# Two-choice mixture of experts in a decoder layer: first 128 slots of each expert in a stage of their own

### What does this kernel compute?

```python
x = x + _L0_attn_ref(_layernorm(x), ...)
x = x + _L0_xattn_ref(_layernorm(x), ctx_512, ctx_512, ...)
x = x + _L0_ffn_ref(_layernorm(x), ...)

def _L0_ffn_ref(hidden_states, wg, fc1_w, fc1_b, fc2_w, fc2_b, ln_gamma, ln_beta):
    ...
    C = k * int(CAP_FACTOR * ((N + E - 1) // E))        # 640 slots an expert
    scores = jax.nn.softmax(x @ wg, axis=-1)
    gates, idx = jax.lax.top_k(scores, k)
    ...
    masks = jax.nn.one_hot(idx, E, dtype=jnp.int32)
    counts = masks.sum(0)
    offsets = jnp.concatenate([jnp.zeros((1, E), jnp.int32), jnp.cumsum(counts, 0)[:-1]], 0)
    loc = jnp.cumsum(masks, 0) - 1 + offsets[None]
    loc_sel = (loc * masks).sum(-1)
    keep = loc_sel < C
    ...
    disp = buf[:E * C].reshape(E, C, D)
    h = jax.nn.silu(jnp.einsum('ecd,ehd->ech', disp, fc1_w) + fc1_b[:, None, :])
    y = jnp.einsum('ech,ehd->ecd', h, fc2_w) + fc2_b[:, None, :]
    combined = jnp.sum(gates[..., None] * ybuf[pos], axis=1)
    res = hidden_states + combined.reshape(B, S, D)
    ...
```

### What does the change do?

In each expert 128 slots become "early" and 512 "late"; the early slots of all experts lie first in `slots_in`. First choices of groups 0 to 2 take the early slots from 0 up, and their second choices those that are left; what doesn't fit goes to the late slots. So second choices of groups 0 to 2 are placed and scattered all at once, after those groups are counted: 12 scatters in slot 88, and the places of group 2 are worked out in slot 86 instead of 90, with its four first-choice scatters. When these 24 have landed, the early rows are loaded, transposed just ahead of the last group's count, and computed (32 up-products of 128 columns, Silu, 32 down-products, bias, scatter of eight result tiles) after the last group's routing has been sent. Then each expert's late rows are computed as before, with 512 columns in one product and four tiles down.

```diff
-HALF = CAP // 2
+LATE = SIZES[-1] * P
+EARLY = CAP - LATE
+EARLY_TOKENS = TOKENS - LATE
+LT = LATE // P
...
+
+
+def places_at(k):
+
+    return G - 2 if k == FIRSTS_SLOT else next(
+        (g for g in range(G) if g != G - 2 and att_at(k, 21) == g), None)
+
+
+def firsts_at(k):
 
 
     found = []
     for g in range(G):
-        first = next(s for s in range(NS * (G + 3)) if att_at(s, 21) == g)
-        for n in range(2 * SIZES[g]):
-            if k == first + (n // 2 if first + GT <= UNITS else 0):
-                found.append((g, n // SIZES[g], n % SIZES[g]))
+        first = next(s for s in range(NS * (G + 3)) if places_at(s) == g)
+        for n in range(SIZES[g]):
+            if k == first + (n // 2 if g < G - 2 else 0):
+                found.append((g, START[g] + n))
     return found
 
 
...
-            def choose(g, r):
...
+                seen = START[G - 1]
+                sl = slice(0, seen)
+                ix2 = ixf[:, 1, sl, 1]
+                keep_second(sl, seen)
+                do(v.tensor_scalar(far[:, sl], aheads[:, sl], EARLY - 0.5, None, ALU.is_gt))
+                do(v.scalar_tensor_tensor(top[:, sl], aheads[:, sl], -float(EARLY), locs[:, 1, sl], ALU.add, ALU.min))
+                link(v.scalar_tensor_tensor(pos[:, 1, sl], ix2, float(EARLY), aheads[:, sl], ALU.mult, ALU.add))
+                link(v.scalar_tensor_tensor(top[:, sl], ix2, float(LATE), top[:, sl], ALU.mult, ALU.subtract))
+                link(v.scalar_tensor_tensor(top[:, sl], top[:, sl], float(LATE0 + LATE - 1), pos[:, 1, sl],
+                                            ALU.add, ALU.subtract))
+                link(v.tensor_tensor(top[:, sl], top[:, sl], far[:, sl], ALU.mult))
+                link(v.tensor_tensor(pos[:, 1, sl], pos[:, 1, sl], top[:, sl], ALU.add))
+                settle(sl, 1)
+                at["seconds"] = n[0]
+                link(v.tensor_scalar_min(taken[:], off[:, seen, 0, :], float(EARLY)))
...
+            def late_spots(g):
...
+                v.wait_ge(dve_done, n[0])
+                for r, base in enumerate((from_low, from_top)):
+                    do(v.tensor_tensor(ahead[:, sl, :] if r else loc[:, 0, sl, :], oh[:, r, sl, :],
+                                       base[:].unsqueeze(1).to_broadcast([P, SIZES[g], 8]), ALU.mult))
+                v.wait_ge(dve_done, n[0])
+                for r, src in enumerate((loc[:, 0, sl, :], ahead[:, sl, :])):
+                    do(v.tensor_reduce(spot[:, r, sl], src, AX.X, ALU.add))
+                v.wait_ge(dve_done, n[0])
...
-                if (g := att_at(k, 21)) is not None:
+                    if g == G - 1:
+                        late_spots(g)
+                if (g := places_at(k)) is not None:
                     places(g)
+                if k == SECONDS_SLOT:
+                    early_seconds()
...
+            v.wait_ge(ld_early, 16)
+            link(v.tensor_tensor(second[:], slot_no[:, 0:1].to_broadcast([P, E2]), off[:, START[G - 1], 0, :],
+                                 ALU.is_ge))
+            link(v.tensor_scalar_mul(second[:], second[:], float(TOKENS)))
+            link(v.tensor_tensor(dest[:, :, 0], xe_early[:, :, P].bitcast(I32), second[:], ALU.add))
+            at["dest_early"] = n[0]
+            link(v.tensor_tensor(firsts[:], off[:, TILES, 0, :], taken[:], ALU.subtract))
+            v.wait_ge(ld_fb, 16)
+            for q in range(EQ):
+                v.wait_ge(dn1_ps, GT * (q + 1))
+                do(v.tensor_tensor(tiles3(yslot[:, q, :]), tiles3(bank[EARLY_BANKS[q]][:]),
+                                   fb_b[:, q * GT:(q + 1) * GT, :], ALU.add))
+                at["yearly", q] = n[0]
...
+            sp.wait_ge(scattered, 16 * 2 * START[G - 1])
+            sp.dma_start(xe_early[:], slots_in[0:LATE0, :].rearrange("(e p) d -> p e d", p=P)).then_inc(ld_early, 16)
...
-                sp.dma_start(xe_tok[:, e % 2, :, :], slots_in[e * CAP:(e + 1) * CAP, :].rearrange(
+                low = LATE0 + e * LATE
+                sp.dma_start(xe_tok[:, e % 2, :, :], slots_in[low:low + LATE, :].rearrange(
                     "(j p) d -> p j d", p=P)).then_inc(ld_xe[e % 2], 16)
...
-                for g, r, j in dispatches_at(k):
-                    if j == 0 and r == 0:
-
-                        if g:
-                            pool.wait_ge(scattered, 16 * 2 * START[g])
-                        else:
-                            pool.wait_ge(zeroed, 16 * (QN + 2 * PG))
-                    if j == 0:
-                        pool.wait_ge(dve_done, at["pos", r, g])
-                    dispatch(r, START[g] + j)
-
-            for q in range(QN):
+                for g, i in firsts_at(k):
...
+                    if i == START[G - 1]:
+                        pool.wait_ge(scattered, 16 * 2 * START[G - 1])
+                        pool.wait_ge(ld_early, 16)
+                    if i == START[g]:
+                        pool.wait_ge(dve_done, at["pos", 0, g])
+                    dispatch(0, i)
+                    if i == TILES - 1:
+                        pool.wait_ge(dve_done, at["pos", 1, g])
+                        for second_of in tiles_of(g):
+                            dispatch(1, second_of)
+                if k == SECONDS_SLOT + 1:
+                    pool.wait_ge(dve_done, at["seconds"])
+                    for i in range(START[G - 1]):
+                        dispatch(1, i)
+
...
+            pool.wait_ge(dve_done, at["dest_early"])
+            for q in range(EQ):
+                pool.wait_ge(dve_done, at["yearly", q])
...
+                    e = q * GT + j
+                    send(q, j, dest[:, e, 0:1])
+            for e in range(E2):
+                pool.wait_ge(dve_done, at["dest", e])
+                for j in range(LT):
+                    pool.wait_ge(dve_done, at["yslot", e * LT + j])
+                    send(e % 2, j, dest[:, e, 1 + j:2 + j])
...
+            for h2 in range(EQ):
+                act.wait_ge(early_ps, h2 + 1)
+                act.activation(xeT_early[:, h2 * GW:(h2 + 1) * GW], bank[B_BANKS[h2]][:], ACT.Copy
+                               ).then_inc(early_T, 1)
+            for e in range(E2):
+                for f in range(FT):
+                    act.wait_ge(up1_ps, e + 1)
+                    act.activation(hid1[:, e, f, :], bank[UP_BANKS[e % 2]][:, f * P:(f + 1) * P], ACT.Silu,
+                                   bias=cols[:, C_FCB + e * FT + f:C_FCB + e * FT + f + 1]).then_inc(hid1_done, 1)
...
-                    act.wait_ge(up2_ps, 2 * FT * (e - 1))
-                act.activation(xeT[:, e % 2, 0:GW], bank[6][:], ACT.Copy).then_inc(xeT_done, 1)
-                act.activation(xeT[:, e % 2, GW:CAP], bank[7][:, 0:CAP - GW], ACT.Copy).then_inc(xeT_done, 1)
+                    act.wait_ge(up2_ps, FT * (e - 1))
+                act.activation(xeT[:, e % 2, :], bank[6 + e % 2][:], ACT.Copy).then_inc(xeT_done, 1)
...
-                    act.activation(hid2[:, e % 2, f, hf * HALF:(hf + 1) * HALF], bank[m % 4][:, 0:HALF],
-                                   ACT.Silu, bias=cols[:, C_FCB + e * FT + f:C_FCB + e * FT + f + 1]
-                                   ).then_inc(hid2_done, 1)
+                    if f == 0:
+                        act.wait_ge(dn1_ps, E2)
+                        if e >= 2:
+                            act.wait_ge(dn2_ps, LT * (e - 1))
+                    act.activation(hid2[:, e % 2, f, 0:LATE], bank[m % 4][:],
+                                   ACT.Silu, bias=cols[:, C_FCB + m:C_FCB + m + 1]).then_inc(hid2_done, 1)
                 if e + 1 < E2:
...
+            def turn_early():
+
+                pe.wait_ge(ld_early, 16)
+                for e in range(E2):
+                    if e % GT == 0:
+                        pe.wait_ge(dve_done, at["h", UNITS - 2 + e // GT])
+                    ins = pe.transpose(bank[B_BANKS[e // GT]][:, e % GT * P:(e % GT + 1) * P],
+                                       xe_early[:, e, 0:P], ident[:])
+                    if e % GT == GT - 1:
+                        ins.then_inc(early_ps, 1)
...
+                if k == EARLY_SLOT:
+                    turn_early()
...
+            def early_down(e):
+                pe.wait_ge(hid1_done, FT * (e + 1))
+                if e == GT:
+                    claim(MIX_BANK, None)
+                for f in range(FT):
+                    ins = pe.matmul(bank[EARLY_BANKS[e // GT]][:, e % GT * P:(e % GT + 1) * P], hid1[:, e, f, :],
+                                    fc2[:, e, f, :], start=(f == 0), stop=(f == FT - 1))
+                ins.then_inc(dn1_ps, 1)
+
+            pe.wait_ge(dve_done, at["acc", G - 1, E1 - 1])
+            for e in range(E2):
+                if e % GT == 0:
+                    pe.wait_ge(early_T, e // GT + 1)
+                for f in range(FT):
+                    if e >= 2 and f == 0:
+                        pe.wait_ge(hid1_done, FT * (e - 1))
```

(179 more changed lines are left out.)

6 lines of the change are left out of this document (removed).

### Where does the old version spend its time?

The page is one execution under the profiler, slowest core; times in us unless marked ns, Lnnn a source line. Parts: engine busy times, 40 slices in busy tenths (PEclk is TensorE's granted clock), DMA queues, the critical chain, the costliest instruction groups (busy, mean ns, idle before and its releaser), DMA issues. The chain is left out here.

```text
span 502.7 us, 5911 instructions
## 1 busy us (share of the span) xinstructions
PE 333.3 (66%) x1697; PEld 226.5 (45%) x1697; DVE 303.9 (60%) x866; ACT 263.8 (52%) x464; POOL 238.5 (47%) x289
## 2 busy tenths in 40 slices
PE   2226657689886999879699688815303999999000
PEld 1103323245554656556367455703302788888000
DVE  1488999847999899999984335454260021122194
ACT  3745545758778897587326756413102746542150
POOL 4335665534546664364482324426341055456374
PEclk9999865779999899999989979975555999999555
DMA  4999200000000000000000000101003123100422
GB/s 99 310 240 333 71 1 1 0 1 0 1 1 0 3 0 2 0 2 0 12 28 7 0 0 28 59 0 37 6 25 90 28 61 84 52 31 24 137 70 63
DMA packets 29458, 23.96 MB, mean 48 GB/s; under 512 B 5430, under 2 KB 23925, under 8 KB 29424
## 3 DMA queue, kind: packets, MB, share of 16 engines
q1 hardware_dynamic: 27032, 19.49, 13.7%
q0 software_dynamic: 2304, 4.04, 2.4%
q10 hardware_dynamic: 88, 0.03, 0.0%
HBM read 13.73 MB, written 10.52 MB: 48 GB/s over the span
## 5 line engine op out<-in xcount | busy, mean ns | idle before, releaser
L940 POOL TENSOR_TENSOR yD<-yD,hc 128x512 f32<-128x512 f32 x64 | 84.3, 1317 | 91.6 <-DVE hc L496 82.5
L1241 PE MATMUL bank<-yD,w 128*128 128x512 f32 x128 | 73.4, 658 | 16.7 <-ACT hid L1062 16.2
L461 DVE TENSOR_TENSOR_SCAN h<-a,bank 128x512 f32<-128x512 f32 x64 | 77.7, 1214 | 1.0 <-DVE bank L448 0.4
L1250 PE MATMUL bank<-w,hid 128*128 128x128 f32 x512 | 73.0, 289 | 0.5 <-DVE lg L577 0.5
L1250 PEld LDWEIGHTS bank<-w,hid 128*128 128x128 f32 x512 | 67.1, 201 | 10.6 <-issue 8.0
L1232 PE MATMUL bank<-rows,selid 99*128 99x512 bf16 x128 | 48.4, 466 | 33.8 <-DVE hc L496 31.8
L997 POOL DMA_INDIRECT y_rows<-yslot,dest x40 | 38.9, 972 | 51.0 <-DVE yslot L751 43.7
L448 DVE TENSOR_TENSOR bank<-bank,u 128x512 f32<-128x512 f32 x64 | 43.7, 682 | 13.4 <-PE bank L1232 13.2
L1062 ACT ACTIVATE hid<-bank,cols 128x512 f32<-128x512 f32 x64 | 43.4, 683 | 15.8 <-PE bank L1241 9.1
L751 DVE TENSOR_TENSOR yslot<-bank,w 128x128 f32<-128x128 f32 x40 | 11.6, 291 | 64.7 <-PE bank L1447 64.7
L1181 ACT ACTIVATE hid<-bank,cols 128x320 f32<-128x320 f32 x64 | 33.7, 527 | 28.9 <-PE bank L1436 28.2
(11 more groups left out here) (194 smaller groups left out, 543.1 us busy)
## 6 DMA issues: line engine op xcount, KB each, us to landing
slots_in<-yslot SPq DMA_DIRECT2D x10, 258.0 KB, 4.2
xe_tok<-slots_in SPq DMA_DIRECT2D x8, 322.5 KB, 3.2
y_rows<-yslot SPq DMA_DIRECT2D x8, 256.0 KB, 4.3
x_tok<-in_x_dram SPq DMA_DIRECT2D x4, 256.0 KB, 4.6
w<-in_L_attn_up_w_dram SPq DMA_DIRECT2D x1, 1024.0 KB
yD<-y_rows SPq DMA_DIRECT2D x4, 256.0 KB, 4.5
xT<-y_rows SPq DMA_DIRECT2D x4, 256.0 KB, 4.9
out_dram<-acc SPq DMA_DIRECT2D x4, 256.0 KB, 2.3
```

Source lines behind the costliest of these rows:

```text
L461: ins = v.tensor_tensor_scan(state_of(k), decay_of(k).rearrange("p j n -> p (j n)"), drive_of(k), 0.0, ALU.mult, ALU.add)
L940: pool.tensor_tensor(grp(yD, g), grp(yD, g), read_of(k), ALU.add).then_inc(summed, 1)
L1241: pe.matmul(bank[UP_BANKS[f % 2]][:, 0:width(g)], w1[:, e, f * P:(f + 1) * P], grp(yD, g), start=True, stop=True).then_inc(up_ps, 1)
L1250: ins = pe.matmul(bank[DOWN_BANK][:, j * P:(j + 1) * P], hid[:, m % 2, f, j * P:(j + 1) * P], w2[:, e, f, :], start=(f == 0), stop=(f == F ...
```

### How fast was the old version?

| what | value |
|---|---|
| time, median of 3 runs | 504.46 us (504.29 to 504.66) |
| profiled execution, its own time | 504.44 us |
| its span in the trace | 502.7 us |
| PE / DVE / ACT / POOL busy | 66% / 60% / 52% / 47% |
| mean granted TensorE clock over the span | 0.852 |

### What was predicted before the run?

TensorE was taken to bound the kernel from the first expert rows on; -14.9 (experts) - 3.5 (clock) - 0.5 (end) - 1 (scan) + 4.5 (last group's chain) = -15.4, so about 489 us, 8 in 10 between 484 and 495.

### Did it help?

Change in run time: -3.2%.

The changed kernel takes 488.90 us (median of 4 runs, 488.08 to 489.82) against 504.56 us before (504.29 to 506.11 in the same comparison): ratio 0.9681, 95% interval 0.9652 to 0.9711. The profiled execution's span is 486.4 us, 16.3 less than 502.7.

The account below looks back on a forecast made before the run.

Parts of the forecast that it names:

- Each expert's 512 rows cost 7.47 us instead of 9.33: Late stage on TensorE: 3.45 + 0.44 + 3.58 = 7.47 us per expert, so eight experts save 14.9 us.
- The early stage takes about 17 us and about fills the idle stretch: TensorE ahead of the late stage: 64 products, about 5 us at half clock, 17 us into a 15.3 us idle stretch.
- The clock is then up for the late stage, some 3.5 us: Start of the late stage: TensorE's clock is already up, returning some 3.5 us of the slow first expert.
- GpSimd's queue holds the last group up by 4 us, the added sums by 0.5: Last group's chain: scatters delay second root 2 us, attention's addition another 2; added routing sums cost 0.5.
- two waits: GpSimd: second normalization root 2 us later behind four scatters; attention's addition another 2 behind 12 scatters and a bias add.
- Fewer VectorE operations in the scan give about 1 us: Scan: fewer VectorE operations save about 1 us.
- One result tile less at the end gives 0.5 us: End of the kernel: one result tile less saves 0.5 us.
- chain: The last group's steps up to the late rows, which were to arrive some 4.5 us later.
- The case that was named for a slower kernel: Early stage all at half clock: 64 products take 29 us, GpSimd's queue costs 10, kernel about 506 us; slower 0.03.

### Why was the prediction right?

The forecast was 489 us (484 to 495); measured were 488.90, and 504.56 before. The main cause is that a fifth of the expert products moved into a stretch in which TensorE stood idle. With those products made to wait until the last group's rows had landed, and nothing else changed, the kernel took 506.4 us instead of 488.9: the gain vanished, and the kernel was 0.4% slower than before (ratio 1.0042, 1.0008 to 1.0077). Step by step:

- *Each expert's 512 rows cost 7.47 us instead of 9.33.* They cost 7.45, so eight experts save 15.0 us (forecast 14.9).
- *The early stage takes about 17 us and about fills the idle stretch.* It ran from 369.3 to 386.4 us, 17.1 us, and TensorE then waited 1.1 us for the late rows, transposed from 387.5 on. Leaving its products out altogether did not make the kernel faster: 491.0 us, and in the trace the late rows came some 0.2 us sooner by it at most. So it is hidden all but for that. The stretch had been read as 15.3 us from a window that opened at 369.0; TensorE stood idle for 17.8 us before those rows (to 384.3), so there was more room than the forecast had counted.
- *The clock is then up for the late stage, some 3.5 us.* Right in kind, a little less in size: behind the experts' 15.0 us, 3.0 of the 18.1 us that the last block lost are left for it. The idle stretch before was granted 0.50, 1.2 GHz of the two levels 1.2 and 2.4; the late stage now starts at 1.00. Without the early products the first up-products took 6.36 us instead of 3.71 and the stage lost 3.1 us; and with 64 products that nobody reads put into the idle stretch of the kernel before, the last block started 2.9 us faster (503.7 us, ratio 0.9967, 0.9938 to 0.9996). The Trainium skill, "TensorE: Matmul & The Clock Gate", Part 1, has the engine at 1.2 GHz when idle and at 2.4 when busy; the trace agrees, with 0.50 after the idle stretch and 1.00 behind the early products.
- *GpSimd's queue holds the last group up by 4 us, the added sums by 0.5.* The queue cost 4.9 us in the profiled execution, 0.5 of them by one scatter that took 1.62 us there and 1.12 in two other traces, and the sums with the load 0.3. With the twelve second-choice scatters of groups 0 to 2 left out and group 2's four first-choice scatters moved back, the attention's addition came 4.85 us earlier and the kernel took 482.0 us. The Trainium skill, the same page, in "Architectural detail: the array is 16× 32×32, not 1× 128×128", has GpSimd's queue strictly first in, first out for each of its cores; the trace agrees, as the bias add, whose input was ready at 341.5 us, started at 355.4, behind the twelfth scatter. The forecast named two waits, one at the second normalization root and one at the attention's addition, as if the order made them. That is half of it: with all sixteen scatters kept but the four put behind that root and the twelve behind the bias add, the addition was on time, and the third root (the one behind the attention's addition) still started 33.1 us after the last expert's addition, where the changed kernel has 32.9 to 33.4 in three traces and the kernel before 28.4. In that run 24.1 us lie between the second root's statistics and the third root, and sixteen scatters of 1.27 us, the bias add of 1.3 and the second root's 2 fill 23.7 of them; the kernel before has 19.5 us there. One run in one other order shows this; an order that leaves some scatters for after the third root was not tried.
- *Fewer VectorE operations in the scan give about 1 us.* The step that missed: the term was too small, and most of it lies elsewhere. At 212 us, well into the scan, the changed kernel led by 0.35 us. By the last expert's addition it led by 2.04. What can be named of that is 1.34 us in group 2's attention: group 1's second choices stood there between the offsets and the row maximum, which starts 4.84 and 4.85 us after them in two traces without the change and 3.50 in five with it. The remaining 0.70 is within what this point wanders: in five traces with the changed code up to there it lay between 325.7 and 327.8 us. How much of the 2.04 is the change's own stays open.
- *One result tile less at the end gives 0.5 us.* Too small as well: from the last down-product to the end it is 1.44. The last scatter starts 3.90 us after that product instead of 4.63; the remaining 0.7 lies behind that scatter, in the readback, the weighting and the last normalization. The readback's last transfer is no shorter (5.22 us, 4.58 before), and no run took this part apart.

The misses are -1.0 (scan) and -0.9 us (end) on one side against +0.8 (chain) and +0.3 (clock, experts) on the other: the trace moved by -16.3 us where -15.4 was forecast, and that the median came out within 0.1 us of the forecast is partly luck. The case that was named for a slower kernel, half clock through the whole early stage, did not occur: the granted clock was 0.50 up to 373 us, 0.77 in the next microsecond and 1.00 from 374 us on, 4.7 us after the products began (about 5 us at half clock were forecast).

### What carries over to other kernels?

Where an engine idles ahead of a long block because the last rows are not known yet, ask which rows are, and give them a stage of their own; whether it is free is read by comparing the length of the idle stretch with the time of that work, its first part at the clock of an idle engine. Then look at who feeds the early stage: work that becomes due all at once lands in a queue beside the one chain that must not wait. First add up its amount against the room in that queue ahead of each step of the chain; where it exceeds the room, another order in front of the same step only moves the wait.

### What had not been expected

- At full clock the first expert's start is no longer TensorE's alone: with 64 unread products ahead of it in the kernel before, ScalarE's table load of 1.28 us, hidden behind slow products until then, stood on the chain (2.9 us won where 3.2 were forecast).
- Code that is the same up to the last expert's addition reached it up to 2.1 us apart (325.7 to 327.8 us), and the granted clock differed ahead of it: between 280 and 300 us it was 0.74 in the four traces that reached it by 326.3 and 0.84 in the one that came last. Why the lower clock goes with the earlier arrival is open.
- In all traces one scatter of 128 rows holds GpSimd for 0.97 to 0.99 us, nearly always with 0.30 between two; only the first of a series took longer, 1.09 to 1.22 us and once 1.62.
